# Routed experts of a transformer layer: tail products in row halves, experts handled in twos

**Trace summary.** One profiled execution on the slowest core, in us unless ns is written; L12 is line 12 of the kernel. 1 busy time (PEld: TensorE's weight loads), 2 busy tenths in 40 slices (PEclk: granted clock), 3 DMA queues, 4 the chain that ended last, 5 costly groups with the idle time before them and its releaser, 6 DMA issues.

```text
span 619.5 us, 14349 instructions
## 1 busy us (share of the span) xinstructions
PE 554.4 (89%) x4301; PEld 492.2 (79%) x4301; DVE 340.9 (55%) x1024; ACT 287.2 (46%) x847; POOL 341.5 (55%) x348
## 2 busy tenths in 40 slices
PE   5688999999998977989999999999999999999800
PEld 4588999999997865868888888888888888888700
DVE  7546888788887677734444444444444444444300
ACT  4778877877788762112333333333333333333300
POOL 6921465445455466721666666666666666666720
PEclk9988999999998777998999999999999999999955
DMA  8999997623223221243999999999999999999666
GB/s 278 370 404 402 400 354 253 217 75 106 80 80 112 69 92 71 103 151 104 225 218 238 239 227 222 236 234 231 223 236 237 228 227 237 236 223 226 87 166 135
DMA packets 78351, 127.79 MB, mean 206 GB/s; under 512 B 9984, under 2 KB 63040, under 8 KB 74944
## 3 DMA queue, kind: packets, MB, share of 16 engines
q0 software_dynamic: 26768, 59.00, 38.7%
q1 hardware_dynamic: 49776, 64.51, 35.0%
q10 hardware_dynamic: 1760, 3.69, 1.7%
HBM read 61.98 MB, written 66.06 MB: 207 GB/s over the span
## 4 chain that ended last, share of the span: by engine, by line
PE 80%; ACT 7%; DVE 5%; DMA 3%; issue 2%; POOL 0%; ACTq 0%; POOLq 0%; DVEq 0%
PE PS L697 18%; PE PS L701 9%; PE PS L712 9%; PE PS L714 9%; PE PS L684 4%; PE PS L535 4%; PE PS L592 3%; ACT SM L777 3%; PE PS L552 3%; PE PS L616 3%; PE PS L558 3%; PE PS L474 2%; DMA acc_a<-YE,dest 2%; PE PS L631 2%; PE PS L649 2%
## 5 line engine op out<-in xcount | busy, mean ns | idle before, releaser
L1315 POOL DMA_INDIRECT acc_a<-YE,dest x66 | 102.5, 1553 | 87.6 <-issue 75.6
L697 PE MATMUL PS<-XET,W 128*128 128x256 f32 x512 | 122.7, 383 | 0.4 <-DVE XET L1178 0.4
L1302 POOL DMA_INDIRECT expert_rows<-XR,slot x96 | 94.8, 987 | 51.3 <-issue 28.7
L1315 POOL DMA_INDIRECT acc_b<-YE,dest x62 | 96.2, 1551 | 46.9 <-issue 43.3
L697 PEld LDWEIGHTS PS<-XET,W 128*128 128x128 f32 x512 | 98.2, 192 | 14.2 <-issue 0.6
L911 ACT ACTIVATE YE<-PS,wsel 128x256 f32<-128x256 f32 x128 | 53.7, 470 | 114.3 <-PE PS L714 114.3
L1187 DVE TENSOR_TENSOR HE<-SL,PS 128x256 f32<-128x256 f32 x64 | 27.0, 421 | 135.6 <-ACT SL L899 135.6
L712 PE MATMUL PS<-W,HE 128*128 128x256 f32 x256 | 76.3, 380 | 0.0
L714 PE MATMUL PS<-W,HE 128*128 128x256 f32 x256 | 76.1, 379 | 0.0
L777 ACT ACTIVATE SM<-SM,smax 128x112 f32<-128x112 f32 x256 | 75.1, 390 | 2.2 <-DVE smax L1025 2.2
L701 PE MATMUL PS<-XET,W 128*112 128x256 f32 x256 | 65.7, 379 | 0.0
(11 more groups left out here) (150 smaller groups left out, 898.6 us busy)
## 6 DMA issues: line engine op xcount, KB each, us to landing
expert_rows<-zero POOLq DMA_DIRECT2D x24, 1088.0 KB, 19.3
W<-in_w SPq DMA_DIRECT2D x64, 368.0 KB, 3.8
XG<-expert_rows SPq DMA_DIRECT2D x64, 272.0 KB, 3.9
W<-in_w SPq DMA_DIRECT2D x64, 128.0 KB, 3.8
W<-in_w SPq DMA_DIRECT2D x64, 48.0 KB, 3.9
acc_a<-zero ACTq DMA_DIRECT2D x1, 2432.0 KB, 15.2
acc_b<-X SPq DMA_DIRECT2D x4, 512.0 KB
out<-acc_a POOLq DMA_DIRECT2D x1, 2048.0 KB, 12.9
```

Source lines behind the costliest of these rows:

```text
L697: mm = pe.matmul(PS[:, 2 + q, u * MAIN:u * MAIN + n], W1[:, j, d, u * P:(u + 1) * P], XET[:, q, d, 0:n], start=(d == 0), stop=(d == DC - 1))
L1302: pool.indirect_dma_start(rows, bass.IndirectOffsetOnAxis(ap=slot[:, d2 % UN, k:k + 1], axis=0), XR[:, d2 % UN, :], None, bounds_check=EX ...
L1315: pool.indirect_dma_start(target, bass.IndirectOffsetOnAxis(ap=dest[:, e.slot, t:t + 1], axis=0), YE[:, e.slot, t, :], None, bounds_check= ...
```

**Starting point.**

| what | before |
|---|---|
| time, median of 3 runs | 623.03 us (619.46 to 623.93) |
| profiled execution: its time, its span | 621.24 us, 619.5 us |
| TensorE matmul busy | 554.4 us (89%) |
| VectorE busy | 340.9 us (55%) |
| ScalarE busy | 287.2 us (46%) |
| GpSimd busy | 341.5 us (55%) |
| chain of waits, largest share | PE 80% |
| DMA moved | 127.79 MB, mean 206 GB/s |

**Reference program.**

```python
g = jnp.einsum('ecd,efd->ecf', buf, w_gate)          # 64 experts, D = 256, F = 176
u = jnp.einsum('ecd,efd->ecf', buf, w_up)
eo = jnp.einsum('ecf,edf->ecd', jax.nn.silu(g) * u, w_down)
gathered = eo[se, pos_c] * (sw * valid.astype(sw.dtype))[:, None]
y = jnp.zeros_like(x).at[st].add(gathered).reshape(B, S, D)
return y + _shared_swiglu(hidden_states, sh_gate, sh_up, sh_down)
```

**Change tried.** Wherever the down product is made, an expert's 48 tail rows are no longer padded: for the second tile they stand on partitions 64 to 111, with a second copy of the tail weights there, so that the two tiles' tail products use different rows of the array and different banks. Experts are handled in twos: the down products of both follow the hidden products of the second, the two mains first, then the four tails. This takes four banks for down, so the transposes and the hidden tails have one bank each instead of two. VectorE's tail product is two instructions. Selection weights and destinations have eight places, and are made two experts ahead. The loops are unrolled by eight (`UX = 8`, `choice` is `off % UX`).

```diff
@@ in build
-        wsel = sb("wsel", [P, UN, 2])
+        wsel = sb("wsel", [P, UX, 2])
...
-        dest = sb("dest", [P, UN, 2], I32)
+        dest = sb("dest", [P, UX, 2], I32)
@@ in_flight: the loop is unrolled by UX instead of UN
-            for j in range(UN):
+            for j in range(UX):
                 step(Step(j))
...
-        TAIL = (4, 7)
+        TAIL, DOWN = 4, ((1, 5), (6, 7))
@@ sync, weights
-                sp.dma_start(W2[0:FT, j, 1, :], w2[bass.ds(e, 1), P:F].rearrange("e p n -> p (e n)")).then_inc(ew_loaded[j], 16)
+                for t in range(2):
+                    sp.dma_start(W2[64 * t:64 * t + FT, j, 1, :], w2[bass.ds(e, 1), P:F].rearrange("e p n -> p (e n)"))\
+                      .then_inc(ew_loaded[j], 16)
@@ tensor, rows_t
-                    if base or not e.first(2):
-                        pe.wait_ge(et_evac, e.times(1, base - 1))
+                    if base or not e.first():
+                        pe.wait_ge(et_evac, e.times(1, base))
                     for t in range(nt):
                         for d in range(DC):
-                            mm = pe.transpose(PS[:, e.odd, d * MAIN + t * P:d * MAIN + (t + 1) * P],
+                            mm = pe.transpose(PS[:, 0, d * MAIN + t * P:d * MAIN + (t + 1) * P],
@@ tensor, hidden, ahead of the tail products
+                    if base or not e.first():
+                        pe.wait_ge(h_ready, e.times(2, 2 * base))
@@ tensor, down
-                def down(e):
+                def down_main(e):
                     j, q = e.slot, e.odd
-                    pe.wait_ge(h_ready, e.times(2, 2 * base + 2))
+                    pe.wait_ge(h_ready, e.times(2, 2 * base + 1))
                     if base or not e.first(2):
                         pe.wait_ge(y_ready, e.times(1, base - 1))
                     for t in range(nt):
-                        pe.matmul(PS[:, 5 + q, t * D:(t + 1) * D], HE[:, q, 0, t * P:(t + 1) * P], W2[:, j, 0, :],
+                        pe.matmul(PS[:, DOWN[q][t], 0:D], HE[:, q, 0, t * P:(t + 1) * P], W2[:, j, 0, :],
                                   start=True, stop=False)
-                        mm = pe.matmul(PS[:, 5 + q, t * D:(t + 1) * D], HE[:, q, 1, t * P:(t + 1) * P],
-                                       W2[:, j, 1, :], start=False, stop=True)
+                def down_tail(e):
+                    j, q = e.slot, e.odd
+                    pe.wait_ge(h_ready, e.times(2, 2 * base + 2))
+                    for t in range(nt):
+                        r = slice(64 * t, 64 * t + FT)
+                        mm = pe.matmul(PS[:, DOWN[q][t], 0:D], HE[r, q, 1, t * P:(t + 1) * P], W2[r, j, 1, :],
+                                       start=False, stop=True)
                     mm.then_inc(dn_done, 1)
                 def step(e):
-                    if has(e + 1):
-                        hidden(e + 1)
+                    hidden(e)
                     if has(e + 2):
                         rows_t(e + 2)
-                    down(e)
+                    if e.odd:
+                        down_main(e - 1)
+                        down_main(e)
+                        down_tail(e - 1)
+                        down_tail(e)
@@ scalar, weighted and step
-                        i = act.mul(YE[:, e.slot, t, :], PS[:, 5 + e.odd, t * D:(t + 1) * D], wsel[:, e.slot, t:t + 1])
+                        i = act.mul(YE[:, e.slot, t, :], PS[:, DOWN[e.odd][t], 0:D], wsel[:, e.choice, t:t + 1])
...
-                    if has(e + 1):
-                        silus(e + 1)
-                    weighted(e)
+                    silus(e)
+                    if e.odd:
+                        weighted(e - 1)
+                        weighted(e)
@@ vector
-                    dve.memset(HE[:, :, 1, :], 0.0)
-                    dve.memset(W2[:, :, 1, :], 0.0).then_inc(w2_clear, 1)
...
-                    dve.tensor_tensor(HE[0:FT, q, 1, 0:n], SL[0:FT, q, 1, 0:n], PS[64:64 + FT, TAIL[q], 0:n], ALU.mult)\
-                       .then_inc(h_ready, 1)
+                    for t in range(nt):
+                        c = slice(t * P, (t + 1) * P)
+                        i = dve.tensor_tensor(HE[64 * t:64 * t + FT, q, 1, c], SL[0:FT, q, 1, c],
+                                              PS[64:64 + FT, TAIL, c], ALU.mult)
+                    i.then_inc(h_ready, 1)
                 def step(e):
-                    if has(e + 1):
-                        products(e + 1)
+                    products(e)
                     if has(e + 2):
                         rows_t(e + 2)
-                    if has(e + 1):
-                        choices(e + 1)
+                        choices(e + 2)
```

More of the change, by code:

```diff
@@ L57 @@
 UN = 4
+UX = 8
 SG = 512
@@ L92, in slot, with choice @@
         return self.off % UN
+    @property
+    def choice(self):
+        return self.off % UX
     @property
@@ L222, in build @@
         ln_loaded, wog_loaded = sem("ln_loaded"), sem("wog_loaded")
-        w2_clear = sem("w2_clear")
         ident_ready, mask_ready = sem("ident_ready"), sem("mask_ready")
@@ L318, in in_flight @@
         def in_flight(engine, step):
-            for j in range(UN):
+            for j in range(UX):
                 step(Step(j))
[L322 to L326, removed]
+            with engine.Fori(0, EX // UX - 2) as i:
+                for j in range(UX):
+                    step(Step(UX + j, i, UX))
+            for j in range(UX):
+                step(Step(EX - UX + j))
         def has(e):
             return e.i is not None or 0 <= e.off < EX
-        TAIL = (4, 7)
+        TAIL, DOWN = 4, ((1, 5), (6, 7))
         NE = 3
@@ L388, in step @@
                 if s == LF + 2:
-                    sp.wait_ge(w2_clear, 1)
                     for j in range(UN):
@@ L432, in _ @@
                         weights(i * UN + j, j)
-                sp.wait_ge(ew_loaded[0], 48)
+                sp.wait_ge(ew_loaded[0], 64)
             with sp.Else():
-                sp.wait_ge(ew_loaded[0], 48)
+                sp.wait_ge(ew_loaded[0], 64)
             sp.wait_ge(y_stored[1], 16 * n0 * EX // UN)
@@ L689, in hidden @@
                     j, q = e.slot, e.odd
-                    pe.wait_ge(ew_loaded[j], e.turn(48, 48 + base * 48 // UN))
+                    pe.wait_ge(ew_loaded[j], e.turn(64, 64 + base * 64 // UN))
                     pe.wait_ge(et_evac, e.times(1, base + 1))
@@ L699, in hidden @@
                     mm.then_inc(gu_done, 1)
+                    if base or not e.first():
+                        pe.wait_ge(h_ready, e.times(2, 2 * base))
                     for d in range(DC):
-                        mm = pe.matmul(PS[0:W1C - 2 * P, TAIL[q], 0:n], W1[:, j, d, 2 * P:W1C], XET[:, q, d, 0:n],
+                        mm = pe.matmul(PS[0:W1C - 2 * P, TAIL, 0:n], W1[:, j, d, 2 * P:W1C], XET[:, q, d, 0:n],
                                        start=(d == 0), stop=(d == DC - 1))
                     mm.then_inc(gt_done, 1)
-                def down(e):
+                def down_main(e):
                     j, q = e.slot, e.odd
-                    pe.wait_ge(h_ready, e.times(2, 2 * base + 2))
+                    pe.wait_ge(h_ready, e.times(2, 2 * base + 1))
                     if base or not e.first(2):
@@ L711, in down @@
                     for t in range(nt):
-                        pe.matmul(PS[:, 5 + q, t * D:(t + 1) * D], HE[:, q, 0, t * P:(t + 1) * P], W2[:, j, 0, :],
+                        pe.matmul(PS[:, DOWN[q][t], 0:D], HE[:, q, 0, t * P:(t + 1) * P], W2[:, j, 0, :],
                                   start=True, stop=False)
-                        mm = pe.matmul(PS[:, 5 + q, t * D:(t + 1) * D], HE[:, q, 1, t * P:(t + 1) * P],
-                                       W2[:, j, 1, :], start=False, stop=True)
+                def down_tail(e):
[5 more added lines that the diff above has]
+                                       start=False, stop=True)
                     mm.then_inc(dn_done, 1)
                 def step(e):
-                    if has(e + 1):
-                        hidden(e + 1)
+                    hidden(e)
                     if has(e + 2):
                         rows_t(e + 2)
-                    down(e)
+                    if e.odd:
[3 more added lines that the diff above has]
+                        down_tail(e)
                 rows_t(Step(0))
                 rows_t(Step(1))
-                hidden(Step(0))
                 in_flight(pe, step)
@@ L900, in silus @@
                     act.wait_ge(gt_done, e.times(1, base + 1))
-                    act.activation(SL[0:FT, q, 1, 0:n], PS[0:FT, TAIL[q], 0:n], ACT.Silu).then_inc(silu_ready, 1)
+                    act.activation(SL[0:FT, q, 1, 0:n], PS[0:FT, TAIL, 0:n], ACT.Silu).then_inc(silu_ready, 1)
                 def weighted(e):
@@ L910, in weighted @@
                     for t in range(nt):
```

(29 more changed lines are left out.)

**Outcome.** New time over old: 1.0147, so slower.

| what | before | after |
|---|---|---|
| time, median | 622.5 us (618.0 to 627.19, 10 runs) | 642.44 us (628.63 to 645.21, 10 runs) |
| ratio after/before | | 1.0147, 95% interval 1.0078 to 1.0216 |
| profiled execution: its time, its span | 621.24 us, 619.5 us | 637.46 us, 635.7 us |

The kernel became slower. The ratio takes in only runs within 1.5% of the fastest of their kernel, so it is smaller than the ratio of the medians, 1.032.

What follows compares the result with a forecast made beforehand. GpSimd was taken to bound the kernel at 4.57 us per expert instead of 4.75, saving 11.5 us; with the first YE some 3 us later, net about 9 us off 623 gave 613.5 us, range 600 to 627.

Steps and rivals of the forecast that it cites:

- never waiting for a load: Expert stage: TensorE has never waited for a load, so full DMA engines were held less likely to set the period.
- Two abreast: Tail products on TensorE: the 48-row tails run about two at a time, cutting its period 0.43 us to about 4.33.
- GpSimd as the limit: Scatters in the expert stage: GpSimd becomes the limit at 4.57 us per expert, down from 4.75, saving 11.5 us.
- The single banks: Transposes and hidden tails: one bank each fits under 1.7 us of main hidden products and costs nothing.
- The ends: Outside the steady stage: first YE some 3 us later; the cleared memsets at the start worth nothing.
- the later YE: First YE comes some 3 us later, standing behind the second expert's hidden products.
- The rival: DMA engines limit: 48 KB more per expert grows the period 4.4% to 4.96 us, 636 us; slower by over 1%: 0.17.

**Why the prediction was wrong.**

The forecast was 613.5 us and faster; the kernel took 642.44 us median and was slower (ratio 1.0147, 1.0078 to 1.0216). The main cause: TensorE came to wait for the loads of an expert's routed rows, which the forecast had put at nothing. With these loads issued earlier, and nothing else changed, the kernel took 612.71 us. Taken by steps:

**Main cause, missed.** The forecast held that TensorE would go on never waiting for a load, since it had not before, and it looked at the new order of the products only. SyncE issues the loads. For each place of the ring in turn it issues the next row load (XG), then waits for the down products of the expert that has the place, then issues the weight loads. Before, a down product ended with every expert, and a row load was out some two experts ahead of its use. With the experts in twos both down products end together, at the end of the pair; the row load of the pair's second slot stands behind that wait and behind four weight loads, is issued 2.3 us after the first of them (454.80 against 452.52 us) and has 3.56 us to land. Such a load took 4.6 us in the median; the 3.9 us of the kernel before would have been too long as well. With both row loads issued ahead of the wait, and all else kept (below: the mended kernel), the kernel took 612.71 us (ratio to before 0.981, 0.974 to 0.987) and the expert stage shrank from 319.03 to 293.47 us: 25.6 us of waiting, 0.8 us for each of the 32 pairs, which turned a gain of 13.5 us in the stage (306.94 us before) into a loss of 12.1. The Trainium skill, "DMA: Bandwidth & Descriptors", section "Anatomy of one DMA — SWDGE (gpsimd) path", says that DMA engines do not wait on semaphores, and that a wait is held on the issuing sequencer before dispatch. The section is written for DMAs that GpSimd issues; here SyncE issued them, and the trace agrees: the XG load that was wanted was issued at 454.80 us, after the weight loads of 452.52 to 453.58 us ahead of it in the same sequence.

**Two abreast, right, but mis-sized.** The forecast read from the 32-row score products that half-height products of different rows run two at a time, and took 0.43 us off an expert: 4.75 to 4.33 us. They do run abreast: eight tail records took 1.07 us, and 1.92 us in the mended kernel with the tails of both tiles put on the same rows, which took 637.63 us. But a pair takes 9.05 us where nothing waits, 4.53 us an expert, so the term was 0.23 us (half of 9.51 - 9.05; two experts took 9.51 us before). By the rates of the products a pair should take 9.51 - 0.86 = 8.65 us; the other 0.40 us goes where product heights change: eight full-height records followed by tails take 1.82 us, those following tails 1.83 us, others 1.73 us; and the tails take 1.07 us, not 0.86. The first weight load of the tails starts together with its product, 0.33 us after the load before it ended, where that of the full-height products ahead of them starts 0.11 us before its product. The Trainium skill, "TensorEngine Tiling (Array Packing)", section "Tiling Modes", says that changing the tiling mode drains TensorE. The trace fits this, at about 0.2 us for each of the two changes of a pair. With both tiles' tails on the same rows the changes cost as much (a pair of 9.90 us against 9.51), so the second row group is not what costs. The order in twos lets the four tails of two experts share two changes; no run handled experts one by one with 48-row tails, so what that saves is not shown.

**GpSimd as the limit, wrong.** The forecast took the 1.16 us from YE being ready to the next scatter as work of GpSimd that stays when nothing is waited for, and so 4.57 us an expert. It passes only where GpSimd has waited. In the kernel after, the second expert of a pair finds its YE there already, and its scatter starts 0.30 us after the one before. Timeline of the kernel after, ScalarE's YE and the four scatters of one pair; all of YE is there at 443.28 + 1.57 = 444.85 us, and the second expert's scatters are those into acc_b:

```profile
443.28 1.57 ACT L928 ACTIVATE YE<-PS,wsel 128x256 f32<-128x256 f32 x4 [3.75 <-PE PS L729]
...
445.90 1.55 POOL L1331 DMA_INDIRECT acc_a<-YE,dest  x1 [3.90 <-issue]
...
447.75 1.55 POOL L1331 DMA_INDIRECT acc_a<-YE,dest  x1 [0.30 <-issue]
...
449.61 1.55 POOL L1331 DMA_INDIRECT acc_b<-YE,dest  x1 [0.30 <-issue]
...
451.47 1.55 POOL L1331 DMA_INDIRECT acc_b<-YE,dest  x1 [0.30 <-issue]
```

Four scatters with their gaps are 7.4 us a pair (4 x 1.55 + 4 x 0.30), below TensorE's 9.05. In the mended kernel TensorE was busy for all of 140 us and GpSimd for 95.86 us. That the mended kernel lands at 612.71 us, near the forecast 613.5, is luck: the limit was placed at 4.57 us on the wrong engine, and the right engine, taken for 4.33, needs 4.53.

**The single banks, right but for the start.** The forecast said that one bank for the transposes and one for the hidden tails cost nothing. The mended kernel keeps them, and between 300 and 540 us TensorE never waits there. Once, at the start of the stage, the second expert's transposes wait until VectorE has evacuated the first's; from the first transposes to the first hidden product the kernel after takes 2.54 us (279.72 to 282.26), the kernel before 1.53 us (278.92 to 280.45). Timeline of TensorE, kernel after:

```profile
281.38 1.09 PE L690 MATMUL PS<-ident,XG 128*128 128x128 f32 x4 [0.88 <-DVE XET L1193]
```

**The ends, right in direction, size not shown.** The forecast charged 3 us for the later YE. It shows at the end: the last expert's scatter goes into the same accumulator as the one before it and waits until that one has landed, and the scatter before it starts later than it did. Timeline of GpSimd, before:

```profile
587.65 1.55 POOL L1315 DMA_INDIRECT acc_a<-YE,dest  x1 [0.30 <-issue]
597.85 1.55 POOL L1315 DMA_INDIRECT acc_a<-YE,dest  x1 [8.65 <-DMA acc_a<-YE,dest]
```

and after:

```profile
601.82 1.55 POOL L1331 DMA_INDIRECT acc_a<-YE,dest  x1 [0.30 <-issue]
613.73 1.55 POOL L1331 DMA_INDIRECT acc_a<-YE,dest  x1 [10.35 <-DMA acc_a<-YE,dest]
```

The last product ended at 585.9 us before and 598.8 us after, so the last expert's scatter began 12.0 us and 15.0 us later than it, 3.0 us apart. Only 1.3 us of that is the later start: the scatter waited for began 1.8 us after the last product before (587.65) and 3.1 us after. The other 1.7 us is a longer landing (from that start to the last expert's scatter, 10.2 us before and 11.9 us after), and that time differs among kernels whatever their order: it is 11.3 us in the kernel before with the weight copy added, and 9.3 us in the mended kernel with both tiles' tails on the same rows, where the last expert's scatter begins 12.0 us after the last product. So 1.3 us is what the later YE shows, and that the sum of 3.0 us met the forecast is luck.

**The rival, right side, wrong cause.** The forecast's way to the slow side was full DMA engines, their share being 1.01, with 48 KB more for each expert: 636 us. The time came out on that side, but the added copy by itself, in the kernel before, changed nothing (623.92 us against 624.51 us, ratio 0.9993), and the mended kernel moved 253 GB/s between 420 and 560 us where the kernel before moved 231. The longer landing of the row loads (median 4.6 us, and 5.0 us in the mended kernel, against 3.9 us before) is real and adds to the late issue, but is harmless once they are issued early. With the copy alone the median was 4.2 us, so by these medians the copy accounts for some 0.3 of the 0.7 us, and the rest came with the new order.

**What to carry to other kernels.**

When work is regrouped, look through every queue that waits on the regrouped result, and ask for each transfer that stands behind such a wait how long it then has before its use, against its landing time in the trace; an engine that "never waits for loads" says nothing about that. Products of half height paid here when run side by side (0.86 us a pair by the rates), less what each change of height cost (0.40 us a pair), so it is worth trying to gather them. And read the time from ready to start as work only where the engine starts no sooner when its input has long been there.

**What the runs showed that was not expected.**

- A change from full-height to 48-row products and back cost about 0.4 us of TensorE's time, with two row groups (9.05 us a pair, against 8.65 us by the rates of the products) and with one (9.90 against 9.51).
- A mean DMA share of 1.01 at 231 GB/s left room: with more bytes asked for, the same 140 us carried 242 and 253 GB/s at a share of 1.05, and TensorE waited for none of them.
- GpSimd started a scatter 1.16 us after the YE that it waited for was ready, but 0.30 us after its previous one where YE was already there.
